# A time mixing stage whose last chunk gets an order of its own

### What is the reference?

```python
k, v = xk @ Wk.T, xv @ Wv.T
r = sigmoid(xr @ Wr.T)
# for every token: running max, then out = (e1 * aa + e2 * v) / (e1 * bb + e2)
wkv = _wkv(time_decay, time_first, k, v)
mu = mean(wkv, axis=-1); var = mean(square(wkv - mu), axis=-1)
ln = (wkv - mu) * rsqrt(var + 1e-5) * ln_g + ln_b
rwkv = (r * ln) @ Wo.T
# x1 = x + rwkv * (routed feed-forward output); xn = layernorm(x1)
```

### What does the change do?

The common walk ends with the recurrence (16 steps), and behind it every engine has a written-out list of the remaining work. GpSimd takes the last quotient right behind the gate of the third chunk; the gather of row tile 11 moves behind it. The last chunk's gate is split: GpSimd does the first two channel groups, VectorE the other two. TensorE waits for single groups in the mean, for halves in the variance and in the first output tile of each chunk. The last eight row tiles (8 to 15) are turned into the four PSUM banks of the keys and values in rotation, in place of the one bank `tx`.

```diff
+        LAST = TPB * (TB - 2)
+        def turned(j):
+            return tx if j < LAST else (kp[0], vp[0], kp[1], vp[1])[j % 4]
...
         def walk(step):
-            for s in range(STEPS + 2 * KC + 2):
+            for s in range(STEPS):
                 step(s, s // KC, s % KC)
...
@@ GpSimd @@
-            def gate(b):
-                for h in range(2):
+            def gate(b, halves=(0, 1)):
+                for h in halves:
...
-                    elif c >= 2:
+                    elif c == 2 or (c == 3 and b < TB - 1):
                         gather(TPB * (b - 1) + c)
...
             walk(step)
+            quotient(STEPS - 1)
+            gather(11)
+            for j in range(8, 12):
+                add_x(j)
+            gather(12)
+            gate(TB - 1, (0,))
+            for j in range(13, NT):
+                gather(j)
+            for j in range(12, NT):
+                add_x(j)
...
@@ VectorE @@
             walk(step)
+            b = TB - 1
+            sums(STEPS - 1)
+            low(6)
+            divide(STEPS - 2)
+            divide(STEPS - 1)
+            gate_out(8)
+            gate_out(9)
+            centre(b)
+            moments(8)
+            moments(9)
+            low(7)
+            gate_out(10)
+            norm(b)
+            gate_out(11)
+            invert(4)
+            row_norm(8)
+            dve.wait_ge(s_aff, KC * b + 4)
+            dve.wait_ge(s_rg, KC * b + 4)
+            nc.vector.tensor_tensor(wkv[b % 2][:, 2:4], wkv[b % 2][:, 2:4], r[b % 2][:, 2:4], ALU.mult).then_inc(s_gd, 1)
+            row_norm(9)
+            moments(10)
+            moments(11)
+            low(8)
+            invert(5)
+            row_norm(10)
+            low(9)
+            row_norm(11)
+            gate_out(12)
+            low(10)
+            gate_out(13)
+            low(11)
+            moments(12)
+            gate_out(14)
+            moments(13)
+            invert(6)
+            row_norm(12)
+            gate_out(15)
+            row_norm(13)
+            moments(14)
+            low(12)
+            moments(15)
+            invert(7)
+            row_norm(14)
+            low(13)
+            row_norm(15)
+            low(14)
+            low(15)
...
@@ ScalarE @@
-                    for t in range(TPB):
+                    for t in range(TPB if b < TB - 1 else TPB - 1):
                         silu(TPB * (b - 1) + t)
...
             walk(step)
+            high(6)
+            silu(11)
+            high(7)
+            squares(TB - 1)
+            std(TB - 1)
+            row_std(4)
+            affine(TB - 1)
+            row_std(5)
+            high(8)
+            high(9)
+            for j in range(12, NT):
+                silu(j)
+            high(10)
+            high(11)
+            row_std(6)
+            high(12)
+            row_std(7)
+            high(13)
+            high(14)
+            high(15)
...
@@ TensorE @@
             def mean(b):
-                pe.wait_ge(s_wkv, KC * (b + 1))
                 need(pe, s_std, b)
-                average(wkv[b % 2], s_mean)
+                average(wkv[b % 2], s_mean, lambda k: pe.wait_ge(s_wkv, KC * b + k + 1))

             def variance(b):
-                pe.wait_ge(s_sq, 2 * b + 2)
-                average(sq, s_var)
+                pe.wait_ge(s_ctr, 2 * b + 2)
+                average(sq, s_var, lambda k: pe.wait_ge(s_sq, 2 * b + k // 2 + 1))
...
                 for k in range(KC):
+                    if t == 0 and k % 2 == 0:
+                        if k and b == TB - 1:
+                            pe.wait_ge(s_gd, 1)
+                        else:
+                            pe.wait_ge(s_gt, 2 * b + k // 2 + 1)
                     last = nc.tensor.matmul(ro[t % 2][:], wkv[b % 2][:, k, t * P:(t + 1) * P], w[O_][:, k, :],
...
-                need(pe, s_lo, j)
+                need(pe, s_lo, j if j < LAST else j - 3 if j >= LAST + 4 else 0)
...
             walk(step)
+            turn(7)
+            mean(TB - 1)
+            output(10)
+            variance(TB - 1)
+            output(11)
+            turn(8)
+            turn(9)
+            output(12)
+            output(13)
+            turn(10)
+            turn(11)
+            output(14)
+            output(15)
+            for j in range(12, NT):
+                turn(j)
```

More of the change, by code:

```diff
@@ L798, in time_mix_stage @@
         s_gt = a.sem("gated")
+        s_gd = a.sem("last_half_gated")
         s_th = a.sem("tanh_ready")
@@ L889, in _ @@
             walk(step)
+            store_parts(6)
+            store_x1(8)
+            load_rows(10)
+            store_x1(9)
+            load_rows(11)
+            store_parts(7)
+            store_x1(10)
+            load_rows(12)
+            store_x1(11)
+            load_rows(13)
+            for j in range(8, 12):
+                store_rows(j)
+                store_parts(j)
+            for j in range(12, NT):
+                store_x1(j)
+                if j + 2 < NT:
+                    load_rows(j + 2)
+                if j >= 13:
+                    store_rows(j - 1)
+                if j >= 14:
+                    store_parts(j - 2)
+            store_parts(14)
+            store_rows(15)
+            store_parts(15)
             for t in range(TPB):
@@ L1080, in low @@
                 dve.wait_ge(s_hi, j + 1)
-                nc.vector.tensor_reduce(keep.sums[:, :, 2 * j:2 * j + 2], tx[:]
+                src = turned(j)[:].rearrange("p (c n) -> p c n", n=P) if j >= LAST else tx[:]
+                nc.vector.tensor_reduce(keep.sums[:, :, 2 * j:2 * j + 2], src
                                         .rearrange("p c (b m) -> p c b m", m=MBLK), AX.X, ALU.add).then_inc(s_bs, 1)
-                nc.vector.tensor_tensor(part[j % 2][LO][:], tx[:], f32(part[j % 2][HI][:]), ALU.subtract)\
+                nc.vector.tensor_tensor(part[j % 2][LO][:], src, f32(part[j % 2][HI][:]), ALU.subtract)\
                   .then_inc(s_lo, 1)
@@ L1201, in high @@
                 need(act, s_ps[j % 2], 32 * (j // 2))
-                nc.scalar.copy(part[j % 2][HI][:], tx[:]).then_inc(s_hi, 1)
+                src = turned(j)[:].rearrange("p (c n) -> p c n", n=P) if j >= LAST else tx[:]
+                nc.scalar.copy(part[j % 2][HI][:], src).then_inc(s_hi, 1)
             def step(s, b, c):
@@ L1236, in project, with average @@
                 last.then_inc(sem, 1)
-            def average(src, sem):
+            def average(src, sem, ready):
                 for k in range(KC):
+                    ready(k)
                     last = nc.tensor.matmul(mq[:], mean_w[:], src[:, k, :], start=(k == 0), stop=(k == KC - 1))
@@ L1273, in mean @@
             def mean(b):
-                pe.wait_ge(s_wkv, KC * (b + 1))
                 need(pe, s_std, b)
-                average(wkv[b % 2], s_mean)
+                average(wkv[b % 2], s_mean, lambda k: pe.wait_ge(s_wkv, KC * b + k + 1))
             def variance(b):
-                pe.wait_ge(s_sq, 2 * b + 2)
-                average(sq, s_var)
+                pe.wait_ge(s_ctr, 2 * b + 2)
+                average(sq, s_var, lambda k: pe.wait_ge(s_sq, 2 * b + k // 2 + 1))
             def output(j):
                 b, t = j // TPB, j % TPB
[L1284 to L1287, removed]
+                if j == 0:
+                    pe.wait_ge(s_w[O_], 16)
                 if t < 2:
@@ L1304, in turn @@
                 pe.wait_ge(s_y, j + 1)
-                need(pe, s_lo, j)
+                need(pe, s_lo, j if j < LAST else j - 3 if j >= LAST + 4 else 0)
+                out = turned(j)[:].rearrange("p (c n) -> p c n", n=P) if j >= LAST else tx[:]
                 for c in range(KC):
-                    last = nc.tensor.transpose(tx[:, c, :], y[j % 2][:, c * P:(c + 1) * P], ident[:])
+                    last = nc.tensor.transpose(out[:, c, :], y[j % 2][:, c * P:(c + 1) * P], ident[:])
                 last.then_inc(s_t, 1)
```

### What does the profiler show before the change?

How to read it: one execution, slowest core, us unless ns; L and a number is a source line. 1 busy time by engine, 2 the same in 40 slices (tenths; PEclk the granted TensorE clock), 3 DMA queues, 4 the chain that set the end, 5 groups by cost and what they waited for, 6 DMA issues and landing times. The chain is left out here.

```text
span 2200.2 us, 34584 instructions
## 1 busy us (share of the span) xinstructions
PE 1847.0 (84%) x10272; PEld 1509.0 (69%) x10272; DVE 1254.7 (57%) x2161; ACT 796.8 (36%) x1666; POOL 890.1 (40%) x643
## 2 busy tenths in 40 slices
PE   3299999999999698876538995586799999997996
PEld 2189999999999533332215874475699999995775
DVE  5145555555555569888532552554556666655887
ACT  3132222222222145446122211333566666661121
POOL 0421212122121035545212276400777787773554
PEclk7589999999999899988768998688899999998998
DMA  5420100101010401212246024100688888885554
GB/s 212 181 92 30 59 29 29 57 29 57 29 41 18 188 19 34 81 67 86 95 165 253 1 71 155 49 1 10 235 277 284 279 284 282 281 279 196 194 197 150
DMA packets 97647, 279.17 MB, mean 127 GB/s; under 512 B 13506, under 2 KB 15136, under 8 KB 94240
## 3 DMA queue, kind: packets, MB, share of 16 engines
q1 hardware_dynamic: 80320, 228.29, 29.8%
q0 software_dynamic: 17248, 49.86, 6.9%
HBM read 210.39 MB, written 67.71 MB: 126 GB/s over the span
## 5 line engine op out<-in xcount | busy, mean ns | idle before, releaser
L626 DVE TENSOR_TENSOR rffn_h<-rffn_ps_hidden,rffn_silu 128x128 f32<-128x128 f32 x272 | 79.5, 292 | 302.0 <-ACT rffn_silu L599 302.0
L599 ACT ACTIVATE rffn_silu<-rffn_ps_hidden 128x128 f32<-128x128 f32 x272 | 75.7, 278 | 458.9 <-PE rffn_ps_hidden L674 458.9
L635 DVE TENSOR_TENSOR rffn_y<-rffn_ps_y,rffn_y 128x512 f32<-128x512 f32 x272 | 188.1, 692 | 2.9 <-PE rffn_ps_y L693 1.1
L674 PE MATMUL rffn_ps_hidden<-rffn_w0h,rffn_xsh 128*128 x544 | 157.1, 289 | 7.3 <-issue 4.7
L568 POOL TENSOR_TENSOR rffn_w1l<-rffn_raw,rffn_w1h 128x768 fp32r<-128x768 f32 x32 | 59.2, 1851 | 254.9 <-ACT rffn_w1h L588 254.9
L674 PE MATMUL rffn_ps_hidden<-rffn_w0h,rffn_xsl 128*128 x544 | 154.9, 285 | 0.0
L674 PE MATMUL rffn_ps_hidden<-rffn_w0l,rffn_xsh 128*128 x544 | 154.2, 283 | 0.0
L674 PE MATMUL rffn_ps_hidden<-rffn_w1h,rffn_xsl 128*128 x544 | 153.8, 283 | 0.0
L674 PE MATMUL rffn_ps_hidden<-rffn_w1h,rffn_xsh 128*128 x544 | 153.5, 282 | 0.0
L674 PE MATMUL rffn_ps_hidden<-rffn_w1l,rffn_xsh 128*128 x544 | 153.2, 282 | 0.0
L568 POOL TENSOR_TENSOR rffn_w0l<-rffn_raw,rffn_w0h 128x768 fp32r<-128x768 f32 x32 | 58.9, 1843 | 221.9 <-ACT rffn_w0h L588 221.9
(11 more groups left out here) (620 smaller groups left out, 5894.7 us busy)
## 6 DMA issues: line engine op xcount, KB each, us to landing
moe_raw<-in_moe_w SPq DMA_DIRECT2D x47, 769.5 KB
moe_raw<-in_moe_w SPq DMA_DIRECT2D x47, 768.0 KB, 5.5
rffn_raw<-in_ffn_w SPq DMA_DIRECT2D x16, 1536.0 KB, 6.7
ys<-moe_y SPq DMA_DIRECT2D x47, 512.0 KB
xs<-route_zero SPq DMA_DIRECT2D x17, 256.0 KB
rffn_x_in<-xs SPq DMA_DIRECT2D x17, 256.0 KB, 3.0
ys<-rffn_y SPq DMA_DIRECT2D x17, 256.0 KB, 2.0
y<-in_x SPq DMA_DIRECT2D x4, 1024.0 KB
```

Source lines behind the costliest of these rows:

```text
L599: nc.scalar.activation(sil[n % 2][:], hb[n % 2][:, 0:P], ACT.Silu).then_inc(s_sil, 1)
L626: nc.vector.tensor_tensor(h32[n % 2][:], hb[n % 2][:, P:GU], sil[n % 2][:], ALU.mult).then_inc(s_h32, 1)
L635: nc.vector.tensor_tensor(y[:, t, :], yb[n % 2][:], y[:, t, :], ALU.add).then_inc(s_yadd, 1)
L674: last = nc.tensor.matmul(hb[n % 2][:], xs[p][:, c, t * P:(t + 1) * P], w[j][q][:, bass.ds(mine + c * GU, GU)], start=(c == 0 and m == 0), ...
```

### How long did it take before?

| what | value |
|---|---|
| median of 3 runs | 2207.03 us (2202.37 to 2210.73) |
| profiled execution, its own time | 2202.04 us |
| span of its trace | 2200.2 us |
| mean granted TensorE clock | 0.911 |
| busy in the span: PE, DVE, ACT, POOL | 84%, 57%, 36%, 40% |
| from 1040.73 us to 1141.86 us of the span, 101.13 us: PE, DVE, ACT, POOL busy | 53.05, 50.23, 19.34, 29.22 us |

### What was predicted before the run?

The prediction took the tail behind the last recurrence step as one chain across engines, none full. Gains of 24, 8.5, 5 and 4 us sum to 41.5, less some 2 for handoffs: 2167 us, range 2158 to 2178.

### Did it help?

Run time went down by 1.6%.

The changed kernel takes 2172.17 us (median; 2166.91 to 2172.61) beside 2204.7 us for the kernel before in the same comparison: ratio 0.9835, 95% interval 0.9819 to 0.9851, so faster by 1.65%. The profiled spans are 2165.1 and 2200.2 us, 35.1 us apart.

A forecast was written before the change was run, and what follows sets the result against it.

The forecast's parts named there:

- The last quotient: Tail, quotient moved directly behind the gate: last product at about 1053.3 instead of 1077.5 us, so 24 us gained.
- the gather's leaving: Front of the gate ahead of the last quotient: without the gather the gate starts 1.3 us sooner.
- From the last product to the first output tile: Last chunk's normalization: warm TensorE and split gate, with rows 10 and 11 between, cut 30.5 to about 22, 8.5 us.
- half of the gate on VectorE: Last chunk's gate: 2.3 of 4.65 us goes from GpSimd to VectorE.
- From there to the end: Last chunk's first output tile to the end: about 28.5 instead of 33.8 us, VectorE's work limiting, so 5 less.
- the four banks: Turned tiles at the end of the tail: four banks instead of one let turning overlap, within the 5 us.
- The first two chunks: Two chunks before the last: output starts after half a gate, VectorE's wait shrinks about 2 us each, 4 us.
- The 2 us taken off for handoffs: Taken off the summed gain of 41.5 us: some 2 us for handoffs left out.

### Why was the prediction right, and where its sizes were off?

**The outcome.** Forecast was 2167 us with a range of 2158 to 2178 us, 40 us below the 2207.03 us measured ahead of it; 2172.17 us was measured, 32.5 us below the kernel before in the same comparison. The sum came nearer than its parts: three terms were 4, 1 and 3 us too large and one 3 us too small, which is in part luck. Main cause: the order behind the last recurrence step. The last quotient, once behind the gating of row tiles, now runs while VectorE would wait for output tiles (12.4 us in one piece in the old kernel), and the last chunk's mean follows it at once. Three runs size it. The quotient moved early in the old kernel, nothing else: 15.1 us less. In the changed kernel, output tiles 10 and 11 with their gating put back ahead of the mean: about 7 us lost. In the changed kernel, the old waits for whole chunks in mean, variance and output: about 10 us lost. Together these are about 32 us; the parts were not measured in all combinations, so this is a reading and not a proof that nothing else counts.

**The last quotient: right in mechanism, 4 us too large.** The forecast said that the last product comes 24 us sooner (1053.3 against 1077.5 us). Counted from the start of the gate, plus 1.3 us for the gather that left its front, it was 20.3 us. The forecast took the gather's leaving as a plain gain. What it missed: GpSimd's gate now starts ahead of VectorE's last scans, and these wait for it. The changed kernel (timeline):

```profile
1032.38 5.09 POOL L958 TENSOR_TENSOR mix_wkv<-mix_wkv,mix_r 128x1024 f32<-128x1024 f32 x2
1032.89 2.30 DVE L1053 COPY mix_state<-mix_state 128x2 f32<-128x2 f32 x1
1035.23 3.32 DVE L1057 TENSOR_TENSOR_SCAN mix_state<-mix_e,mix_state 128x512 f32<-128x512 f32 x1
```

The old kernel with the early quotient, where the gather still stands ahead of the gate:

```profile
1041.37 0.15 DVE L1014 COPY mix_state<-mix_state 128x2 f32<-128x2 f32 x1
1041.56 1.28 DVE L1018 TENSOR_TENSOR_SCAN mix_state<-mix_e,mix_state 128x512 f32<-128x512 f32 x1
1042.32 5.88 POOL L927 TENSOR_TENSOR mix_wkv<-mix_wkv,mix_r 128x1024 f32<-128x1024 f32 x2
...
1043.94 2.13 DVE L1024 TENSOR_TENSOR_SCAN mix_state<-mix_e,mix_state,mix_f2v 128x512 f32<-128x512 f32 x1
```

Copy and scan took 5.6 us where the gate was first and 1.4 us where they were first, and there the gate took 5.88 us instead of 4.64. From the end of GpSimd's work on the step before to the end of the last product it was 17.8 us against 14.4 us: the last product came about 3.4 us later by the gather's move, where the forecast had counted 1.3 us of gain. This is read from two kernels that share VectorE's order up to there, and was not run by itself. The Trainium skill (SBUF — State Buffer, "Who interferes with whom") says that a VectorE instruction with two SBUF inputs, or a copy in a two-port mode, and a GpSimd instruction that reads SBUF exclude each other, and that the order of issue decides which one waits; these rows agree in both orders, and whether the small copy ran in such a mode is not shown.

**From the last product to the first output tile: 8.5 us forecast, 7.5 us measured.** The mechanism held in its main part: the mean ended 1.9 us behind the last product instead of 6.1, and the variance's eight matmuls took 3.60 us instead of 5.74. Ahead of the variance TensorE had waited 3.7 us and then turned one tile; now the variance runs right behind an output tile. TensorE's granted clock over this stretch, a share of 2.4 GHz between its levels of 1.2 and 2.4 GHz, was 0.67 before and 0.81 after. A higher clock alone does not shorten the stretch: with the rows put back ahead of the mean, the clock was 0.83 and the stretch grew from 23.0 to 31.3 us. With a change that starts only behind it (the other order of stores), it took 21.3 us, so the miss of 1 us is within what executions differ by. One term was empty: half of the gate on VectorE. With the whole gate on GpSimd the stretch was 20.6 us and the kernel took 2171.14 us, as TensorE works on the first half while the second is made.

**From there to the end: 5 us forecast, 2.3 us measured.** The forecast expected the four banks to let turning overlap, and VectorE's list to set the pace. The step that failed is the second: SyncE's list did. It held a ready store behind one that wasn't ready: rows that were normed by 1070.26 us were issued at 1074.87, behind another tile's parts. A row norm waited 4.3 us for that store, and GpSimd waited 5.4 us for two loads of residual rows behind parts too. With only the order of these stores and loads changed, both waits went and this stretch fell from 31.5 to 27.9 us, near the 28.5 of the forecast. The loads seem to count for most of it: with the whole gate on GpSimd the row norm waited only 0.3 us, and the stretch was still 30.8 us. With one bank in place of four it rose to 34.4 us, but the kernel took 2170.63 us, no longer than with four.

**The first two chunks: 4 us forecast, 7.1 us seen.** The mechanism was right (output starts behind half a gate), the size too small. The forecast took about 2 us for each chunk; VectorE's gating of the first output tile started 3.0 us sooner in the first chunk, and the gate-to-gate intervals shrank by 3.1 and, without the gather, 3.8 us. The size is uncertain by about 2 us, as the time from the first chunk's gate to the third's was 157.2 us in the old kernel and 159.3 us in the old kernel with the early quotient, which does not touch it. In the changed kernel it was 149.0 us, and 158.2 us with the waits for whole chunks put back in mean, variance and output.

**The 2 us taken off for handoffs.** The forecast put them within the stage. The two traces show a loss of that size behind it: from the last low part to the next stage's first matmul it takes 16.3 us instead of 14.9, with a longer wait for the load of the turned rows. Three variants of the changed kernel took 14.8 to 15.0 us there and one 16.1, so a difference between executions is as likely as a cost of the change; the cause stays open.

### What carries over to other kernels?

When a pipelined loop drains, its steady order is no longer the right one: find the longest chain in the tail (here quotient, mean, variance, norm, gate, output), put each link at the head of its engine's list, and fill the gaps with the rest. Moving one link alone gives back part of its gain where the next link's engine still has other work ahead of it (with the quotient moved alone, the last product came 23.8 us sooner and the kernel took 15.1 us less). Then read the queue of stores and loads as one more in-order engine, and take a wait for a whole chunk apart before splitting the work between engines: the split wait was worth about 10 us, the split gate nothing.

### What did the runs show of the hardware?

Whether VectorE or GpSimd started first decided here which one lost time, by microseconds: a copy of two elements for each partition took 2.30 us behind a running GpSimd product and 0.15 us ahead of it, and a scan 3.32 and 1.28 us. Reciprocals were not touched: 3.33 us while GpSimd ran its products beside one (VectorE from 1042.14 us on, in the changed kernel), 3.32 us with GpSimd idle (from 1073.50 us on, in the old kernel). In the other order GpSimd's pair of products took 5.88 us instead of 4.64.
